# Opening of a four-stage block: per-feature norm weights applied after the transpose, query weights and the last context chunk in pieces

### Which function is being tuned?

```python
x = x + L0_xattn(layernorm(x), ctx)      # 32 heads of 16, 8 KV heads
x = x + L0_ffn(layernorm(x))             # routed low-rank experts
x = x + L1_xattn(layernorm(x), ctx)      # 16 heads of 96, keys = context + x
x = x + L1_ffn(layernorm(x))             # int8-style FFN
# inside L0_xattn:
x = rmsnorm(x) * ln_w
q = einsum('bqd,hd->bqh', x, wq); k = einsum('bkd,hd->bkh', ctx, wk); v = einsum('bkd,hd->bkh', ctx, wv)
```

### What was edited?

The norm weights are loaded as a 128 x 4 tile (feature on the partition) and applied as the per-partition scale of the eviction of the transposed `x`, now one instruction for each 128-feature chunk on both engines. The first half of the query weights' columns is loaded ahead of `wk`, the second after the context. The fourth context chunk is split in two pieces of columns (802 and 799), each with a high and a low instruction of its own. The matmuls that keep TensorE busy are 11 and 11 where they were 14 and 8.

```diff
...
 
 
     GROUP0, SEL = (("Q", 0), ("K", 0), ("K", 1), ("K", 2), ("K", 3), ("Q", 1)), 8
-    WARM, BETWEEN = 14, 8
+    WARM, BETWEEN = 11, 11
+    WQ = [slice(n * L.DO // 2, (n + 1) * L.DO // 2) for n in range(2)]
+    EVEN = 2 * KCH[1][0]
+    LAST = (0, EVEN), (EVEN, CTX)
     BEGUN, SOON = 4, 5
     opening = [turn_of("M", 0, k) for k in range(FILLS)] + [turn_of("S", 0, 0)]
     opening += [turn_of("M", 1, k) for k in range(BEGUN)]
...
         piece_in = aT_raw[:, :].bitcast(F32).rearrange("p (b n) -> p b n", b=2)
         xn = flats(2 * TT * D).bitcast(F32).rearrange("p (t n) -> p t n", t=TT)
         o_sb = sb("o", [P, QL], F32)
-        lnw = smalls(2 * D).bitcast(F32)
+        lnw = smalls(2 * DC).bitcast(F32)
...
         w1_view = w1_in[:, :].rearrange("p (c n) -> p c n", c=DC)
 
         s_x, s_lnw, s_wk, s_wq, s_wv, s_wo = (sem(f"{n}_in") for n in ("x", "lnw", "wk", "wq", "wv", "wo"))
+        s_wq1 = sem("wq_rest_in")
         s_ctx = [sem(f"context_in{c}") for c in range(DC)]
         s_w1 = sem("w1_in")
         s_const, s_step, s_ones, s_ones1 = (sem(n) for n in ("const", "dve_step", "ones", "ones_next"))
...
         @block.sync
         def _(sp):
             sp.dma_start(x_sb[:, :, :], a["x"].rearrange("(t p) n -> p t n", p=P)).then_inc(s_x, 16)
-            sp.dma_start(lnw[:, :], a["ln_w"].partition_broadcast(P)).then_inc(s_lnw, 16)
-            sp.dma_start(wq_in, by_chunk(a["wq0"])).then_inc(s_wq, 16)
+            sp.dma_start(wq_in[:, :, WQ[0]], by_chunk(a["wq0"])[:, :, WQ[0]]).then_inc(s_wq, 16)
             sp.dma_start(wk_in, by_chunk(a["wk0"])).then_inc(s_wk, 16)
+            sp.dma_start(lnw[:, :], a["ln_w"]).then_inc(s_lnw, 16)
             for c in range(DC):
                 sp.dma_start(ctx_in[:, c, :], a["ctxT"][c * P:(c + 1) * P, :]).then_inc(s_ctx[c], 16)
+            sp.dma_start(wq_in[:, :, WQ[1]], by_chunk(a["wq0"])[:, :, WQ[1]]).then_inc(s_wq1, 16)
             sp.dma_start(wv_in, by_chunk(a["wv0"])).then_inc(s_wv, 16)
             for s in range(2):
                 for raw, n in ((q_raw, R * QL), (k_raw, CTX)):
...
             sp.wait_ge(s_plo, 2)
             sp.dma_start(w1_view, by_chunk(a["wv1"])).then_inc(s_w1, 16)
 
-            sp.wait_ge(s_lo, DC + 2)
+            sp.wait_ge(s_lo, DC + 4)
             sp.dma_start(k1[L1.HD:L1.HD + 2, 0, :, :].rearrange("p g n -> p (g n)"), a["ones"]).then_inc(s_ones1, 16)
             sp.wait_ge(s_ones1, 16)
             sp.dma_start(ffn.wr_in[:, :, :], by_chunk(a["wR"])).then_inc(s_keys, 16)
...
                 settled(pool.tensor_scalar(src, src, scale, 0.0, ALU.mult, ALU.add))
                 pool.tensor_tensor(dst[:, 1, :, :], src, dst[:, 0, :, :], ALU.subtract).then_inc(s_plo, 1)
 
-            lower(DC + 3, wv, wv_in, L.sv)
+            lower(DC + 5, wv, wv_in, L.sv)
             both(s_w1, 1, wkv1[0], w1_view, L1.sk)
 
             def split(src, hi, lo):
...
 
             act.wait_ge(s_var, 1)
             act.activation(std[:, :], var[:, :], ACT.Sqrt).then_inc(s_std, 1)
-            context_high = lambda c: high(hT[:, 0, c, QL:S_KEY], ctx_in[:, c, :], 1.0, s_ctx[c])
+            def context_high(c, a0=0, b0=CTX):
+                high(hT[:, 0, c, QL + a0:QL + b0], ctx_in[:, c, a0:b0], 1.0, s_ctx[c])
 
             def query_high(n):
                 act.wait_ge(s_q, n + 1)
...
                                 "p (t g d) -> p t g d", t=mu, g=G), ACT.Copy, scale=1.0 / L.sv)
                 ins.then_inc(s_vc, 1)
 
-            high(wq[:, 0, :, :], wq_in, L.sq, s_wq)
+            high(wq[:, 0, :, WQ[0]], wq_in[:, :, WQ[0]], L.sq, s_wq)
+            act.wait_ge(s_lnw, 16)
             for j in range(TT):
                 act.wait_ge(s_t, j + 1)
-                act.activation(hT[:, 0, :, j * P:(j + 1) * P], psum[:, XB[j], :].rearrange("p (c n) -> p c n", c=DC),
-                               ACT.Copy).then_inc(s_thi, 1)
+                for c in range(DC):
+                    ins = act.activation(hT[:, 0, c, j * P:(j + 1) * P], psum[:, XB[j], c * P:(c + 1) * P], ACT.Copy,
+                                         scale=lnw[:, c:c + 1])
+                ins.then_inc(s_thi, 1)
             high(wk[:, 0, :, :], wk_in, L.sk, s_wk)
-            for c in range(DC - 1):
-                context_high(c)
+            context_high(0)
+            context_high(1)
             query_high(0)
-            context_high(DC - 1)
+            context_high(2)
+            for a0, b0 in LAST:
+                context_high(DC - 1, a0, b0)
+            high(wq[:, 0, :, WQ[1]], wq_in[:, :, WQ[1]], L.sq, s_wq1)
             for n, (a0, ln) in enumerate(KCH):
                 act.wait_ge(s_k, n + 1)
                 act.activation(k_flat[:, 0, a0:a0 + ln], psum[:, KB[n], 0:ln], ACT.Copy, scale=1.0 / L.sk).then_inc(s_khi, 1)
...
             after(dve.reciprocal(rstd[:, :], std[:, :]))
             settle()
             for j in range(TT):
-                after(dve.tensor_scalar(xn[:, j, :], x_sb[:, j, :], mv[:, j, 0:1], rstd[:, j:j + 1],
-                                        ALU.subtract, ALU.mult))
-            settle()
-            dve.wait_ge(s_lnw, 16)
-            for j in range(TT):
-                dve.tensor_tensor(xn[:, j, :], xn[:, j, :], lnw[:, :], ALU.mult).then_inc(s_xn, 1)
+                dve.tensor_scalar(xn[:, j, :], x_sb[:, j, :], mv[:, j, 0:1], rstd[:, j:j + 1], ALU.subtract,
+                                  ALU.mult).then_inc(s_xn, 1)
 
             def low(dst, src, scale, n):
                 dve.wait_ge(s_hi, n)
                 dve.scalar_tensor_tensor(dst[1], src, scale, dst[0], ALU.mult, ALU.subtract).then_inc(s_lo, 1)
 
-            context = lambda c: [hT[:, s, c, QL:S_KEY] for s in range(2)]
+            def context(c, n, a0=0, b0=CTX):
+                low([hT[:, s, c, QL + a0:QL + b0] for s in range(2)], ctx_in[:, c, a0:b0], 1.0, n)
+
             def query_low(n):
                 dve.wait_ge(s_qhi, n + 1)
                 dve.scalar_tensor_tensor(q_flat[:, 1, 2 * n:2 * n + 2, :],
                                          psum[:, OT, :].rearrange("p (m q) -> p m q", q=QL), 1.0 / L.sq,
                                          q_flat[:, 0, 2 * n:2 * n + 2, :], ALU.mult, ALU.subtract).then_inc(s_qlo, 1)
 
-            low([wq[:, s, :, :] for s in range(2)], wq_in, L.sq, 1)
+            low([wq[:, s, :, WQ[0]] for s in range(2)], wq_in[:, :, WQ[0]], L.sq, 1)
+            dve.wait_ge(s_lnw, 16)
             for j in range(TT):
                 dve.wait_ge(s_thi, j + 1)
                 cols = slice(j * P, (j + 1) * P)
-                dve.tensor_tensor(hT[:, 1, :, cols], psum[:, XB[j], :].rearrange("p (c n) -> p c n", c=DC),
-                                  hT[:, 0, :, cols], ALU.subtract).then_inc(s_tlo, 1)
+                for c in range(DC):
+                    ins = dve.scalar_tensor_tensor(hT[:, 1, c, cols], psum[:, XB[j], c * P:(c + 1) * P], lnw[:, c:c + 1],
+                                                   hT[:, 0, c, cols], ALU.mult, ALU.subtract)
+                ins.then_inc(s_tlo, 1)
             low([wk[:, s, :, :] for s in range(2)], wk_in, L.sk, 2)
-            for c in range(DC):
-                if c == DC - 1:
-                    query_low(0)
-                low(context(c), ctx_in[:, c, :], 1.0, 3 + c)
+            context(0, 3)
+            context(1, 4)
+            query_low(0)
+            context(2, 5)
+            for n, (a0, b0) in enumerate(LAST):
+                context(DC - 1, 6 + n, a0, b0)
+            low([wq[:, s, :, WQ[1]] for s in range(2)], wq_in[:, :, WQ[1]], L.sq, 8)
             for n, (a0, ln) in enumerate(KCH):
                 dve.wait_ge(s_khi, n + 1)
                 dve.scalar_tensor_tensor(k_flat[:, 1, a0:a0 + ln], psum[:, KB[n], 0:ln], 1.0 / L.sk,
...
 
             def keys(c):
                 for n, (a0, ln) in enumerate(KCH):
+                    if c == DC - 1:
+                        pe.wait_ge(s_lo, 6 + n // 2)
                     for o, (wp, xp) in enumerate(PASSES):
                         ins = pe.matmul(psum[:, KB[n], 0:ln], wk[:, wp, c, :], hT[:, xp, c, QL + a0:QL + a0 + ln],
                                         start=c == 0 and o == 0, stop=c == DC - 1 and o == len(PASSES) - 1)
...
 
             def queries(a0, b0):
                 for n, u, o in query_ops[a0:b0]:
-                    if u == 0 and o == 0:
-                        wait(pe, s_qlo, n)
+                    if n == 1 and u == 0 and o == 0:
+                        pe.wait_ge(s_lo, 8)
+                        pe.wait_ge(s_qlo, 1)
                     c, wp, xp = OPS[o]
                     m = 2 * n + u
                     ins = pe.matmul(psum[:, OT, u * QL:(u + 1) * QL], wq[:, wp, c, m * P:(m + 1) * P],
...
             pe.wait_ge(s_tlo, TT)
             queries(0, len(query_ops) // 2)
             for c in range(DC):
-                pe.wait_ge(s_lo, 3 + c)
+                if c < DC - 1:
+                    pe.wait_ge(s_lo, 3 + c)
                 keys(c)
 
```

(2 more changed lines are left out.)

### What does the profiler show before the change?

How to read it: one execution, slowest core, us unless ns; L and a number is a source line. 1 busy time by engine, 2 the same in 40 slices (tenths; PEclk the granted TensorE clock), 3 DMA queues, 4 the chain that set the end, 5 groups by cost and what they waited for, 6 DMA issues and landing times. The chain is left out here.

```text
span 425.1 us, 7658 instructions; the slowest of 8 cores (419.0 to 425.1 us)
## 1 busy us (share of the span) xinstructions
PE 387.9 (91%) x3033; PEld 183.6 (43%) x3033; DVE 294.0 (69%) x460; ACT 255.6 (60%) x382; POOL 213.6 (50%) x251
## 2 busy tenths in 40 slices
PE   5499999999999999999998998898988998999986
PEld 2254833233323333333335546743444454555443
DVE  3559778978798787872026455978869989980164
ACT  1546356876777677768735125345776796898152
POOL 4007033976966676672120006676878576598020
PEclk9889999999999999999999999998999999999999
DMA  6982951011110112200000013530222222201300
GB/s 128 336 186 114 158 179 55 2 50 51 46 55 26 49 52 51 64 13 2 0 2 1 2 43 98 224 99 12 98 93 51 97 77 92 101 19 37 148 2 25
DMA packets 15263, 31.23 MB, mean 73 GB/s; under 512 B 1951, under 2 KB 4281, under 8 KB 15193
## 3 DMA queue, kind: packets, MB, share of 16 engines
q1 hardware_dynamic: 15227, 30.74, 25.0%
HBM read 29.12 MB, written 1.62 MB: 72 GB/s over the span
## 5 line engine op out<-in xcount | busy, mean ns | idle before, releaser
L568 DVE TENSOR_REDUCE a_mpart<-a_ps 128x2 f32<-128x1024 f32 x96 | 113.8, 1221 | 18.1 <-PE a_ps L726 16.7
L484 ACT ACTIVATE a_p<-a_ps 128x1024 f32<-128x1024 f32 (+1 forms) x104 | 104.7, 1022 | 32.5 <-PE a_ps L753 30.8
L1414 POOL TENSOR_TENSOR loan<-loan 128x512 f16<-128x512 f32 (+1 forms) x60 | 71.6, 1204 | 30.2 <-ACT loan L1501 29.3
L767 PE MATMUL a_ps<-a_p,a_v 128*32 128x256 f32 (+1 forms) x832 | 66.2, 391 | 0.2 <-ACT a_p L484 0.2
L1697 PE MATMUL a_ps<-a_q,a_k 98*128 98x512 f16 (+1 forms) x180 | 49.7, 385 | 0.0
L1555 DVE TENSOR_REDUCE a_mpart<-a_ps 128x1 f32<-128x512 f32 (+1 forms) x64 | 39.1, 636 | 14.8 <-PE a_ps L1668 14.3
L1711 PE MATMUL a_ps<-loan,a_v 128*97 128x512 f16 (+1 forms) x180 | 48.9, 383 | 0.1
L1500 ACT ACTIVATE loan<-a_ps 128x512 f32<-128x512 f32 (+1 forms) x60 | 36.4, 607 | 19.7 <-PE a_ps L1711 17.3
L753 PE MATMUL a_ps<-a_q,a_k 64*128 64x512 f16 (+1 forms) x208 | 40.7, 388 | 0.9 <-ACT a_p L484 0.8
L726 PE MATMUL a_ps<-a_k,a_q 64*128 64x512 f16 (+1 forms) x224 | 33.8, 334 | 4.2 <-ACT a_p L484 3.2
L1501 ACT ACTIVATE loan<-a_ps 128x512 f16<-128x512 f32 (+1 forms) x60 | 36.5, 608 | 0.0
(11 more groups left out here) (251 smaller groups left out, 609.8 us busy)
## 6 DMA issues: line engine op xcount, KB each, us to landing
a_k<-in_ctxT SPq DMA_DIRECT2D x4, 800.5 KB, 15.2
a_aT<-in_wq SPq DMA_DIRECT2D x12, 256.0 KB, 2.6
a_stage<-in_wo SPq DMA_DIRECT2D x12, 256.0 KB, 3.1
f_raw<-in_Wd SPq DMA_DIRECT2D x4, 688.0 KB, 6.8
f_raw<-in_Wg SPq DMA_DIRECT2D x5, 512.0 KB, 3.4
f_raw<-in_Wu SPq DMA_DIRECT2D x5, 512.0 KB, 3.6
a_v<-in_wq SPq DMA_DIRECT2D x1, 1024.0 KB, 11.6
a_v<-in_wo SPq DMA_DIRECT2D x1, 1024.0 KB, 5.9
```

The lines of the kernel that those rows point to most:

```text
L484: act.activation(p_buf[0:n, e % NP, :, :], psum[0:n, bank:bank + 2, :], ACT.Exp, scale=float(HD) ** -0.5).then_inc(s_exp, 1)
L568: ins = dve.tensor_reduce(parts[:, :, m], psum[:, bank:bank + 2, 0:ln], AX, ALU.max)
L767: ins = pe.matmul(oT[row:row + VW, :], v_all[0:n, t, s * NG + g, :], p_buf[0:n, e % NP, s, r * QL:(r + 1) * QL], start=t == 0, stop=t == T ...
L1414: pool.tensor_tensor(p16[0:n, buf, 1, :], p32[0:n, buf, :], p16[0:n, buf, 0, :], ALU.subtract).then_inc(s_plo, 1)
```

### How long did it take before?

| quantity | value |
|---|---|
| time before, median of 3 runs | 427.04 us (426.75 to 427.35) |
| profiled execution, its own time | 426.88 us |
| span of its slowest core (core 5) | 425.1 us |
| spans of the 8 cores | 419.0 to 425.1 us |
| busy PE / DVE / ACT / POOL, share of the span | 91% / 69% / 60% / 50% |
| PE busy in the first two of 40 slices | 5 and 4 tenths |
| DMA busy in the first four of 40 slices | 6, 9, 8 and 2 tenths |

### Faster or slower?

Change in run time: -1.0%.

The changed kernel takes 422.5 us (median of four runs, 422.40 to 423.06) against 427.12 us: a ratio of 0.9896 with a 95% interval of 0.9871 to 0.9921. That is about 4.5 us faster, with an interval of 3.4 to 5.5 us.

The account below looks back on a forecast made before the run. The prediction took the opening to be bound by input transfers: 2.4 us for 0.75 MB moved from ahead of the context plus 1 us for the copied row, together 3.4, so 427.04 less 3.4 is 423.6 us, within 420.8 to 426.2.

Parts of the forecast that it names:

- the opening is bound by transfers and its delay carried to the end: Opening, input transfers: they bound it, and what follows the keys carries the delay; core 5 ends 393.5 us after first key eviction.
- The transfers at 3.4 us: Ahead of the context: 0.75 MB less at about 320 GB/s, 2.4 us, plus 1 us from the slow 5 to 9 us.
- that 1: Core 5's slow 5 to 9 us: up to 3.2 us return if the copied row caused it; 1 us counted.
- the first queries leave the path: Opening queries: transposed x is ready earlier, so they leave the path; no gain of their own in the sum.
- Nothing counted for the split of the fourth chunk: Fourth context chunk: keys may begin sooner, but second-half query weights stand ahead; VectorE at 4.6 us against 4.7, counted nothing.
- The way to the other side: Second half of query weights lands over 4 us after the chunk, engines queue: about 428.5 us; chance of slower 0.06.

### Why was the prediction right, and where a term was mis-sized?

The forecast was 423.6 us, within 420.8 to 426.2; measured were 422.5 us, and the forecast gain of 3.4 us lies at the lower end of the measured interval of 3.4 to 5.5. The main cause of the 4.5 us is that 0.75 MB no longer goes ahead of the context, so that ScalarE begins its last chunk 3.6 us earlier on the mean of the cores (21.5 us instead of 25.1), and everything behind the keys moves with it. With the old transfers put back under the new instructions the kernel took 425.95 us, against 422.5 for the changed kernel on the same chip: 3.4 us hang on the transfers. What is left, about 1 us with an interval of 0 to 1.8, is the work on the engines.

**That the opening is bound by transfers and its delay carried to the end: right.** From the first key eviction to the end the cores took 393.2 us on the mean before and 393.0 after. Putting the old transfers ahead of the context, but behind what the queries need, cost 3.7 us by itself (426.24 us; 3.2 by the mean core span) though the queries ran as early and as fast as in the changed kernel. That the slowest cores alone also agree, 393.5 and 393.8 us, is in part luck: the one before lost 1.2 us to a short stretch of low clock near 290 us, the one after 1.5 us to one at 36 to 40 us.

**The transfers at 3.4 us: right in the sum, less so in its parts.** Put back alone, the copied norm row cost 1.5 us: 0.7 for its bytes (0.25 MB of different rows in its place: 423.18 us) and 0.8 because 128 copies of one row are slower to read. Forecast were 0.8 and 1, and that 1 was a choice between 0 and 3.2. The second half of the query weights alone cost 1.2 us where 1.6 were forecast. It delays the chunk by 2.2 us, more than forecast, but when it is there early ScalarE and VectorE don't wait for it ahead of the key evictions, and from the chunk to the first exponential the kernel then takes 30.2 us instead of 31.0.

**That the first queries leave the path: right, but counted at nothing, and this is the mis-sized term.** Before, TensorE stood idle for 5.88 us on the slowest core and then ran them at about half the clock, in 5.18 us instead of 2.79. On four of the eight cores before this reached the first exponential: it came 31.8 to 32.6 us after the last chunk, and 30.93 us after it on the other four. On two of them TensorE was still busy with earlier keys when the last were ready; on the other two the last key matmuls themselves ran slowly, in 3.9 us instead of 2.2. Over all cores it is 0.7 us: the mean from chunk to first exponential fell from 31.7 to 31.0 us. The core spans of the two profiles differ by 4.3 us, which are 3.6 of the chunk and these 0.7; the forecast had 3.4 and 0. A run points the same way: with the old transfers and more matmuls to bridge the wait the time fell from 425.95 to 425.05 us, though the chunk came no earlier. So the 3.4 us of the transfers and this part overlap: late transfers also make the queries late and slow, and the shares of the two can't be added up.

**Nothing counted for the split of the fourth chunk: right, though TensorE did not wait as assumed.** The reason given was that the second half of the query weights and VectorE's work on it cover the split, since VectorE begins the key parts 4.6 us after the chunk instead of 4.7. It begins them 4.70 us after on the slowest core, and 5.3 us after on the mean of the cores. TensorE can begin the row maxima before that, after two of ScalarE's evictions, 4.37 us after the chunk instead of 5.60; but its next work waits 0.8 us for VectorE, and the lead is nearly gone at the first exponential: 30.8 us after the chunk in two pieces, 30.9 with the chunk whole. The kernel with the chunk whole took 422.66 us, a single run. With the old transfers in front, where the second half comes before the chunk, the split does pay: 29.4 to 29.9 us from chunk to first exponential.

**The way to the other side**, that this half crawls in over 4 us after the chunk, came near but cost little: ScalarE could convert it 2.47 us after on the slowest core (26.03 less 23.56), 3.1 on the mean of the cores and 3.96 on one. On the two cores where it comes latest the split loses: there the first exponential follows 31.3 and 31.7 us after the chunk.

### What carries over to other kernels?

Order the first loads by when the work needs them, not by tensor: 0.75 MB out of the way of the operand that ends the opening was worth 3.4 us here. A load moved back is not free: half of the query weights behind the context brought the last chunk 2.2 us forward and the time only 1.2. In this kernel a small vector that scales features cost less as one number to a partition behind a transpose than copied to all partitions. When a wait is shortened, follow the next stage past its first instruction: here TensorE could begin after two evictions on ScalarE, and then waited for the slower chain on VectorE beside it.

### What did the runs show of the hardware?

Reading one row 128 times was slower than reading 128 rows: 0.8 us on the time for 0.25 MB, with the throughput near 61 to 113 GB/s for 1.6 us, while eight cores did it at once. Whether the eight cores hinder each other there was not tried.

The same query weights in two transfers of 1 KB rows instead of one of 2 KB rows cost 0.7 us (426.68 against 425.95 us), with 4,193 packets instead of 3,665 in the first 40 us and the last context chunk at 27.0 us instead of 25.4 on the mean of the cores. The Trainium skill ("DMA: Bandwidth & Descriptors", Specifications) puts full rate at 512 bytes and more; the difference between these two runs points the other way, though they also differ in when the first half may be converted, so it is not isolated, and they ran in different rounds.

Short stretches at lower clock, where they fell in a stage bound by TensorE, cost more than a microsecond each. Cores that show one near 280 to 296 us need 393.5 us from the first key eviction to the end, cores without any 392.3 us (before: cores 0, 2, 3, 5 against 4 and 7). The changed kernel's slowest core has its own at 36 to 40 us (0.59), and needs 27.35 us from the first maxima to the first exponential instead of the 25.6 to 25.8 of its other cores. The opening's low clock is gone on all eight cores of the changed kernel's profile, where seven had it before; in a second profile of the changed kernel one core has it.
